# Direct tiles for the sixth block of a graph product, and a third product begun from pieces that stay in the ring

### Which function is being tuned?

```python
edge_index = jnp.stack([src, dst])
h = jnp.maximum(_layernorm(x, axis=-1), 0.0)
x = x + _L0_gnn_ref(h, edge_index)              # three products with edge counts, scaled by degrees
h = jnp.maximum(_layernorm(x, axis=-1), 0.0)
x = x + _L1_gnn_ref(h, edge_weight, ...)        # one product with edge weights (SAGE)
h = jnp.maximum(_layernorm(x, axis=-1), 0.0)
x = x + _L2_gnn_ref(h, src, dst, edge_weight, ...)   # two products with edge weights (CHEB1, CHEB2)
h = jnp.maximum(_layernorm(x, axis=-1), 0.0)
x = x + _L3_gnn_ref(h, src, dst, ...)           # attention

def _L0_gnn_ref(emb, edge_index):
    ...
    def lgconv(x):
        msgs = x[row] * norm[:, None]
        return jax.ops.segment_sum(msgs, col, num_segments=num_nodes)
    x = emb
    acc = x
    for _ in range(N_LAYERS):
        x = lgconv(x)
        acc = acc + x
    return acc / (N_LAYERS + 1)
```

### What was edited?

The sixth block of the first product (tiles 20 to 23) is no longer read from the ring. TensorE multiplies each of its tiles, 128 columns wide, straight from the buffer in which ScalarE has split it, and adds that tile's part of the second product in the same visit. One piece of each of the blocks 0, 1, 2, 3 and 5 (sources 20 to 24) is loaded whole into the five slots of the ring; it serves the middle and the end of the second product and then the first five sources of the same blocks in the third (`third_tails`). The third product so streams four pieces of a block instead of five. The end of the second product is one source of each block, and `by_nodes` of its seven blocks follow one another with the tails of the third between them. The last tile's counts wait until tile 23's have been stored from the same buffer. Weights for the two kept blocks are loaded during the third product, as their buffers come free.

```diff
@@ -50,13 +50,16 @@
 PIECES = T // PIECE
 KEPT = (1, 4)
 STREAMED = (0, 2, 3, 5)
-FIRST_STREAMED = (0, 1, 2, 3, 5)
+FIRST_STREAMED = (0, 1, 2, 3)
 SECOND_ORDER = (5, 6, 4, 0, 1, 2, 3)
 SECOND_STREAMED = (0, 1, 2, 3)
 THIRD_ORDER = (4, 0, 1, 2, 3, 5, 6)
-STAYS = (0, 1)
 SLOT_OF = (4, 2, 3, 0, 1)
-EARLY = -1
+EARLY, MIDDLE, TAILS = -1, -2, -3
+MIDDLE_ORDER = (0, 1, 2, 3, 5)
+TAILS_ORDER = (5, 0, 1, 2, 3)
+TAILS_SLOTS = (4, 0, 1, 2, 3)
+THIRD_BANKS = {5: 7, 0: 1, 4: 6, 1: 0, 2: 3, 3: 4, 6: 5}
 KEPT_OUT = T - 2
 SLOTS = 18
 ROOTS_BEHIND = 4 * (T // 4 - 2) + 2
@@ -322,19 +326,24 @@
 
     def stages():
 
-        early = [(EARLY, n) for n in SECOND_STREAMED]
-        return [stage for block in all_blocks() for stage in ([block] + early if block == (0, KEPT[1]) else [block])]
+        extra = [(EARLY, n) for n in SECOND_STREAMED] + [(MIDDLE, n) for n in MIDDLE_ORDER]
+        extra = {(0, KEPT[1]): extra, (1, SECOND_ORDER[-1]): [(TAILS, n) for n in TAILS_ORDER]}
+        return [stage for block in all_blocks() for stage in [block] + extra.get(block, [])]
 
     def source_order(prop, n):
 
         if prop == EARLY:
             return tuple(range(4 * n, 4 * (NC - 2)))
+        if prop == MIDDLE:
+            return tuple(range(4 * n if n == KEPT[1] else 4 * (NC - 2), T - 1))
         if prop == 1 and n < NC - 1:
-            return tuple(range(4 * n if n == KEPT[1] else 4 * (NC - 2), T))
+            return (T - 1,)
+        if prop == TAILS:
+            return tuple(range(T - PIECE, T))
         if prop == 2 and n == order_of(2)[0]:
             return (*range(20, 25), *range(16, 20), *range(16))
-        if prop == 2 and n in STAYS:
-            return (*range(T - PIECE, T), *range(T - PIECE))
+        if prop == 2 and n in TAILS_ORDER:
+            return tuple(range(T - PIECE))
         return tuple(range(T))
 
     def pieces_of(prop, n):
@@ -358,10 +367,12 @@
 
     def slot_of(prop, n, q):
 
-        if prop == 1:
-            return {NC - 2: q, NC - 1: None, KEPT[1]: None}.get(n, n)
-        if prop == 2 and n in STAYS and q == PIECES - 1:
-            return n
+        if prop == 0 and n == NC - 2:
+            return None
+        if prop in (MIDDLE, 1, TAILS):
+            return {NC - 2: PIECES - 1, NC - 1: None, KEPT[1]: None}.get(n, n)
+        if prop == 2 and n in STREAMED:
+            return TAILS_SLOTS[((PIECES - 1) * STREAMED.index(n) + q) % PIECES]
         if prop >= 2:
             return SLOT_OF[q] if n in streams(prop) else None
         if (prop, n, q) == (0, KEPT[1], PIECES - 1) or prop == EARLY or n in streams(prop):
@@ -401,7 +414,9 @@
         prop, n = all_blocks()[g]
         if prop == 1:
             return {0: 0, NC - 1: 1}.get(n, 2 + n)
-        return 1 if (prop, n) == (0, NC - 1) else g % 2
+        if prop == 2:
+            return THIRD_BANKS[n]
+        return 2 if (prop, n) == (0, NC - 1) else g % 2
 
     with nc.Block() as block:
         @block.sync
@@ -467,26 +487,33 @@
                 for n in order_of(prop):
                     if prop == 0 and n < NC - 2:
                         tiles_stored(tiles_of(n).stop - 1)
-                    if prop == 0 and n == NC - 2:
-                        tiles_stored(KEPT_OUT - 1)
-                    if n in KEPT and prop in loads_of(n) and prop != 1:
-                        sp.wait_ge(*((sums_ready, all_blocks().index((prop - 1, n)) + 1) if prop else (xs_ready, NC)))
-                        keep(dram, n, range(PIECES - 1 if prop == 0 else PIECES))
-                    if prop == 1 and n == 0:
+                    if n in KEPT and prop in loads_of(n) and prop == 0:
+                        sp.wait_ge(xs_ready, NC)
+                        keep(dram, n, range(PIECES - 1))
+                    if (prop, n) == (2, NC - 2):
                         sp.wait_ge(kept_out_stored, 16)
-                        for landed in half_landed:
-                            sp.wait_ge(landed, 16)
-                    stream(dram, prop, n, range(1, PIECES) if (prop, n) == (2, STAYS[0]) else range(PIECES))
+                    if (prop, n) == (SAGE, 0):
+                        keep_weights(KEPT[1], range(4, PIECES))
+                        keep_weights(KEPT[0], range(3))
+                    stream(dram, prop, n)
+                    if (prop, n) == (SAGE, 0):
+                        keep_weights(KEPT[0], range(3, PIECES))
+                    if (prop, n) in ((2, 2), (2, 3)):
+                        keep_weights(KEPT[1], range(2 * n - 4, 2 * n - 2))
                     if (prop, n) == (0, KEPT[1]):
                         for m in SECOND_STREAMED:
                             stream(dram, EARLY, m)
+                        for m in MIDDLE_ORDER[:-1]:
+                            stream(dram, MIDDLE, m)
                         sp.wait_ge(c_stored[1], 16 * PAIRS)
+                        sp.wait_ge(tile_used, 2)
                         keep(dram, n, (PIECES - 1,))
+                        tiles_stored(KEPT_OUT - 1)
+                        stream(dram, MIDDLE, NC - 2)
                     if (prop, n) == (1, SECOND_ORDER[-1]):
                         sp.wait_ge(w_split, T + 1)
-                        sp.wait_ge(counts_kept, 3)
+                        sp.wait_ge(counts_kept, 4)
                         keep(dram, KEPT[0], range(2))
-                        stream(dram, 2, STAYS[0], range(1))
                         sp.wait_ge(deg_summed, 2)
                         sp.wait_ge(w_stored, 16 * (T + 1))
                         keep(dram, KEPT[0], range(2, PIECES - 1))
@@ -566,14 +595,14 @@
                 nc.scalar.copy(k["w_neigh"][:], turned[:, 0, 0:D]).then_inc(turned_copied, 1)
                 nc.scalar.copy(k["w_self"][0:D, :], turned[0:D, 0, D:2 * D]).then_inc(turned_copied, 1)
 
-            def pass_on(q, j, roots=False):
+            def pass_on(q, j, roots=False, after_use=0):
                 t = 4 * q + j
                 split_done(t)
@@ -593,9 +622,10 @@
             act.wait_ge(w_split, KEPT_OUT + 1)
             act.wait_ge(counts_kept, 1)
             act.dma_start(by_tile(counts_dram)[KEPT_OUT].rearrange("p (q f) -> p q f", q=PIECES),
-                          ring[:, :, 3].rearrange("p q s c -> p q (s c)")).then_inc(kept_out_stored, 16)
+                          c_both[:, 0, :, 0:PIECE * P]).then_inc(kept_out_stored, 16)
             act.dma_start(by_tile(weights_dram)[KEPT_OUT].rearrange("p (q f) -> p q f", q=PIECES), w_runs
                           ).then_inc(w_stored, 16)
+            act.wait_ge(counts_kept, 2)
             act.wait_ge(groups_landed, NG)
             for f, half in enumerate(halves):
                 act.dma_start(cells[:, half].rearrange("p s c two -> p (s c two)"),
@@ -609,7 +639,6 @@
                 act.wait_ge(post_filled, g - 1)
                 nc.scalar.copy(y_t[:, g % 2, 0:w], banks[:, sums_bank(g), 0:w]).then_inc(sums_read, 1)
 
-            copy_sums(NC)
             act.wait_ge(w_stored, 16 * T)
             act.wait_ge(deg_summed, 1)
             for f, half in enumerate(halves):
@@ -987,12 +1017,16 @@
             def keep_counts(n):
 
                 if n == NC - 2:
+                    dve.wait_ge(c_stored[0], 16 * PAIRS + 16)
+                    dve.wait_ge(tile_used, KEPT_OUT - 4 * n)
                     dve.wait_ge(cells_landed, 16 * KEPT_OUT + 16)
-                    nc.vector.tensor_copy(ring[:, :, 3].rearrange("p q s c -> p q (s c)"),
+                    nc.vector.tensor_copy(c_both[:, 0, :, 0:PIECE * P],
                                           cells[:, :, :, 1].rearrange("p (q s) c -> p q (s c)", q=PIECES)
                                           ).then_inc(counts_kept, 1)
+                    nc.vector.tensor_copy(ring[:, PIECES - 1, 3], cells[:, T - PIECE:T, :, 1]).then_inc(counts_kept, 1)
                     return
-                dve.wait_ge(c_stored[0], 16 * PAIRS + 16)
+                dve.wait_ge(kept_out_stored, 16)
+                dve.wait_ge(tile_used, T - 1 - 4 * (NC - 2))
                 for f, half in enumerate(halves):
                     dve.wait_ge(half_landed[f], 16)
                     qs = slice(half.start // PIECE, half.stop // PIECE)
@@ -1058,11 +1092,9 @@
                         dve.wait_ge(post_read, g + 1)
                         link(nc.vector.tensor_tensor(acc[:, ts], acc[:, ts] if prop else h[:, ts], narrow, ALU.add))
                         if g == NC - 3:
-                            last_early = (EARLY, SECOND_STREAMED[-1], PIECES - 2)
-                            dve.wait_ge(piece_used[PIECES - 2], released[last_early])
                             keep_counts(NC - 2)
                             sum_weights(KEPT_OUT, KEPT_OUT + 1)
-                        if g == NC:
+                        if g == NC + 2:
                             sum_weights(T - 1, T + 1)
                         if g == NC + 4:
                             scales_of_weights()
@@ -1296,14 +1328,121 @@
                     if s == last_of_piece(EARLY, n, q)[1]:
```

(170 more changed lines are left out.)

### What did one profiled run look like?

The page is one execution under the profiler, slowest core; times in us unless marked ns, Lnnn a source line. Parts: engine busy times, 40 slices in busy tenths (PEclk is TensorE's granted clock), DMA queues, the critical chain, the costliest instruction groups (busy, mean ns, idle before and its releaser), DMA issues. The chain is left out here.

```text
span 2371.0 us, 39257 instructions
## 1 busy us (share of the span) xinstructions
PE 1322.5 (56%) x12270; PEld 730.0 (31%) x12270; DVE 1705.0 (72%) x4272; ACT 617.0 (26%) x1672; POOL 1566.5 (66%) x1191
## 2 busy tenths in 40 slices
PE   3233332333333232333325772499999979999998
PEld 2222222222222222222221220144344433333334
DVE  8999999999999999999990000133221358999996
ACT  0000000013233231322111112010000238777774
POOL 2888888888888888888887778400000138888885
PEclk6555555555555555555557886699999989999997
DMA  6666666456665666564549997999997955333332
GB/s 223 194 178 175 189 186 171 111 136 169 195 167 167 184 169 202 167 167 118 138 94 332 357 357 211 307 384 357 395 397 276 334 166 164 107 106 106 106 107 56
DMA packets 253764, 481.70 MB, mean 203 GB/s; under 512 B 130709, under 2 KB 140092, under 8 KB 243932
## 3 DMA queue, kind: packets, MB, share of 16 engines
q1 hardware_dynamic: 113180, 229.09, 28.0%
q10 hardware_dynamic: 26000, 245.78, 26.0%
q0 software_dynamic: 114480, 5.67, 11.7%
HBM read 312.54 MB, written 167.91 MB: 203 GB/s over the span
## 5 line engine op out<-in xcount | busy, mean ns | idle before, releaser
L1401 POOL DMA_INDIRECT table<-held x782 | 1217.1, 1556 | 296.1 <-issue 265.3
L804 DVE SCALAR_TENSOR_TENSOR resident<-banks,ring,resident 128x128 bf16<-128x128 f32 (+9 forms) x790 | 694.5, 947 | 0.0
L1180 PE MATMUL banks<-ring,resident 128*128 128x6 bf16 x4290 | 127.0, 167 | 803.5 <-DVE held L821 803.5
L1603 DVE TENSOR_TENSOR att<-att,banks_d 128x1024 f32<-128x1024 f32 (+1 forms) x350 | 366.0, 1085 | 30.1 <-POOL att L1668 23.0
L1180 PEld LDWEIGHTS banks<-ring,resident 128*128 128x128 bf16 x4290 | 120.5, 104 | 816.3 <-DVE held L821 816.3
L1668 POOL TENSOR_SCALAR att<-att 128x1024 f32<-128x1024 f32 (+1 forms) x350 | 320.7, 936 | 76.7 <-ACT att L1567 76.6
L540 ACT ACTIVATE held<-held 128x128 f32<-128x128 f32 x575 | 171.9, 302 | 762.7 <-DMA weights_dram<-held 730.7
L1339 PE MATMUL banks<-ring,scaled 128*64 128x512 f32 x1120 | 296.9, 618 | 126.1 <-DVE ring L991 72.3
L1567 ACT ACTIVATE att<-banks_d 128x1024 f32<-128x1024 f32 (+1 forms) x350 | 302.1, 915 | 93.1 <-PE banks_d L1691 93.0
L1453 POOL DMA_DIRECT2D parts_dram<-scaled x7 | 5.5, 779 | 381.3 <-DVE scaled L1029 381.1
L1128 PE MATMUL banks<-ident,held 128*128 128x128 f32 x790 | 187.0, 423 | 2.1 <-DVE held L783 2.1
(11 more groups left out here) (227 smaller groups left out, 1462.9 us busy)
## 6 DMA issues: line engine op xcount, KB each, us to landing
table<-acc ACTq DMA_DIRECT2D x100, 800.0 KB
held<-table ACTq DMA_DIRECT2D x24, 3200.0 KB
ring<-weights_dram SPq DMA_DIRECT2D x60, 1280.0 KB, 13.1
ring<-counts_dram SPq DMA_DIRECT2D x54, 1280.0 KB, 14.5
weights_dram<-held ACTq DMA_DIRECT2D x25, 1600.0 KB, 9.3
counts_dram<-c_tile ACTq DMA_DIRECT2D x24, 1600.0 KB, 5.5
count<-counts_dram SPq DMA_DIRECT2D x150, 256.0 KB, 2.6
table<-held POOLq DMA_INDIRECT x782
```

The costliest lines, as they stand in the source:

```text
L804: ins = nc.vector.scalar_tensor_tensor(equal[b][:, OWN_AT[j]:OWN_AT[j + 1]], key_row[b][:, 0:(j + 1) * P], keys[:, bass.ds(g * G + j, 1)], ...
L1180: nc.tensor.matmul(sums, equal[b][:, at:at + P], parts_g[:, b, j, :], start=False, stop=True, skip_group_check=True)
L1401: nc.gpsimd.indirect_dma_start(out=table, out_offset=bass.IndirectOffsetOnAxis(ap=cell[:, slot, j:j + 1], axis=0), in_=amount[:, slot, j, ...
L1603: ins = nc.vector.tensor_tensor(att[:, j, pairs[f], 0:W], att[:, j, pairs[f], 0:W], times, ALU.mult)
```

### What were the times without the change?

| what | before |
|---|---|
| median of three runs | 2372.0 us |
| profiled execution, its own time | 2372.65 us |
| its span | 2371.0 us |
| TensorE busy | 1322.5 us (56%) |
| VectorE busy | 1705.0 us (72%) |
| ScalarE busy | 617.0 us (26%) |
| GpSimd busy | 1566.5 us (66%) |
| mean DMA rate | 203 GB/s |

### Faster or slower?

The edit saved 0.55% of the run time.

The kernel after takes 2357.5 us (median of four, 2356.1 to 2358.8) beside 2371.5 us before: ratio 0.9945, 95% interval 0.9931 to 0.9960, 14 us faster. 2354 us was predicted. The sum came out near; its two gaining terms did not, one far too large and one far too small.

The account below looks back on a forecast made before the run. Data arrival was taken to bound the stretch until tiles 23 and 24 came, then TensorE with DMA close behind. Gains of 14 and 4 us made 2372 - 18 = 2354 us, range 2344 to 2368.

Parts of the forecast that it names:

- its two gaining terms: 14 us less from the first product's end to the third's, and 4 us in the second layer's product.
- The first product ends near 1542 us again, because TensorE then waits for the last tile: End of the first product: TensorE waits for the same halves of tiles, so it again ends near 1542 us.
- From there to the end of the third product 98 us instead of 112: First product's end to third product's end: 98 us of counted sources, turns and waits, 14 us less than before.
- The wait for pieces behind the weights: Third product: about 3 us of TensorE waiting for pieces queued behind the weights, counted within the 98 us.
- Four pieces of weights that are already there are worth 4 us in the second layer's product: Second layer's product: four pieces of weights there at its start, DMA 94% busy, gain 4 us.
- Attention and the later products only move: Everything behind the second layer's product: shifts in time only, with no gain or loss in the sum.
- The rival that the turns in a row and ring waits bring the time to 2376 us: Later tile 24 and seven turns exposing VectorE cost 15 us, ring waits 7 more: 2376 us; slower given 0.08.
- TensorE's work ahead of the last tile counts: After 1516 us: the first 45 sources removed buy little at first; the gain is less left to do from 1542.

### Why the prediction came near, and which of its steps missed

The main cause of the measured 14 us: the product of the second layer, which the transfers had paced at 3.3 us a piece, runs at TensorE's pace after the change, in 89.4 us instead of 105.4 us, because eight pieces of its weights go through the queue ahead of it, in time in which the queue would else wait for slots of the ring. With those loads put back to their old place, DMA's share from 1600 to 1640 us was 0.71; with them it was 1.02 and 1.04. This pays because the stretch ahead of the product has become cheaper (between 1538 us and the end of the third product 16 pieces go into the ring instead of 23, and about 12 us of TensorE's work are done before the last tile comes), so that the product starts only 3.0 us later. Neither half does it alone: with the early weights alone in the kernel before, the product was as short (89.3 us) but started 17.6 us later, and the time did not fall (ratio 1.0010); with all of the change but the early weights, it started 9.4 us sooner than before but lasted 108.9 us, and 4.6 us were gained.

Point by point:

- *The first product ends near 1542 us again, because TensorE then waits for the last tile.* Right for the kernel after: 1542.1 us, with a wait of 3.55 us for that tile. The kernel before ended it at 1542.8 us without such a wait, with TensorE busy all the time from 1516 us.
- *From there to the end of the third product 98 us instead of 112.* Mis-sized: it took 106.4 us (1542.1 to 1648.5). The wait for pieces behind the weights, put at 3 us, was 5.8 us. The ten passes after it ran at a granted clock of 0.50 and took 2.6 us more than at full clock. The Trainium skill, in "TensorE: Matmul & The Clock Gate" (What's actually happening), says that an idle TensorE is throttled to 1.2 GHz and that activity releases it; the trace agrees, with 0.50 behind the wait and 1.00 ahead of it. Another 2.5 us went to 20 passes behind the turns of the second product, at a mean clock of 0.76 (7.06 us instead of 4.51 us). Together that is 7.9 of the 8.4 us that were missed; the sum had priced every pass at full clock.
- *No step for the stretch ahead of the second layer's product.* This was missed: TensorE stood for 8.7 us there, as the first streamed piece had gone into the queue behind four pieces of kept weights. The product started 3.0 us later than before, where the sum had it 14 us sooner; the 8.4 us of the step above and these 8.7 us are that error.
- *Four pieces of weights that are already there are worth 4 us in the second layer's product.* This step failed most: the product became 16.0 us shorter. Eight pieces go into the queue ahead of the product, not four, and each was priced too low. The prediction read DMA's share, 94%, from one window that held two stages. Cut at the end of that product, the kernel before has 1.04 and 396 GB/s in the first stage and 0.85 in the second; the first is paced by transfers outright. An estimate from these rows: at 3.3 us a piece, four pieces are worth 13 us and eight 26 us, and the gain ends where TensorE's own 89.4 us are reached, at 16.0 us.
- *Attention and the later products only move.* Right: 611.4 us before, 610.5 us after.
- *The rival that the turns in a row and ring waits bring the time to 2376 us.* The time did not come: tile 24's last half was copied by 1538.4 us, 1.2 us sooner than before, and between the turns TensorE had bare waits of 0.92 and 0.52 us alone. Its ring waits did come, 2.8 us more than the sum had in the third product and 8.7 us behind it, but the shorter product outweighed them.

So 14 + 4 was forecast and -3.0 + 16.0 came, with 0.9 us behind: the total was near by luck, because two errors cancelled. That TensorE's work ahead of the last tile counts was right, though not only for the reason given. With the middle of the second product put behind the first product's last block, the whole gain went (ratio 1.0003). In that trace VectorE's sum of degrees came 11 us later and the queue waited for it, 24.1 us instead of 13.3 us, so that TensorE still waited for pieces afterwards (5.6 and 9.2 us). And with three of the five pieces that stay in the ring loaded again, 7 us of the gain went: bytes count too, since the queue is nearly always full from 1561 us to the start of the product (DMA share 1.00, 375 GB/s).

What stays open: how much of the 14 us each part is worth by itself. Undone one at a time, the early weights, the early middle of the second product and three of the pieces that stay in the ring cost 8.5, 14 and 7 us, more in sum than the whole, so their worth cannot be added up. No run undid the direct tiles of the sixth block alone; that they matter by making room for the middle ahead of the last tile is argued, not shown.

### What carries over to other kernels?

Cut the windows of a profile where the pace may change hands, before a DMA share is put into a sum: 94% hid a stage at full rate. Where transfers pace a stage, price it by pieces times the time of one, 3.3 us here, down to the time that the engine needs by itself, and ask what the queue could have moved earlier; here all of the change without the early weights, its saved bytes included, gave 4.6 of the 14 us. In a queue that is served in order, put loads whose buffers are free ahead of loads that must wait for a slot, even if the first consumer then starts a little later: the other order took 9 us more here.

### What did the runs show that had not been expected?

A single transfer that waits holds all behind it: with the streamed pieces put ahead of the kept weights the queue issued nothing for 17 us behind one slot, and it stood for 13 us (24 us with the middle of the second product late) behind one reduction of VectorE. A piece waits for those ahead of it even when its own slot is free: 13.1 us from issue to use behind four pieces of weights, 5.8 us without them. In the 20 us windows between 1640 and 1720 us in which the DMA share read 1.04, the rate was 395 to 396 GB/s in every kernel that has such a window. The Trainium skill, in "HBM Reference" (Specifications (TRN2)), gives about 358 GB/s as a core's share and about 425 GB/s for a core that streams alone; this core, alone, lies between them, and the measured rate is what the times here go by.
